# Splitting the transposed attention weights two key pairs at a time

## The edit

One ACT operation writes two adjacent slots of `pT_hi`, and one POOL operation two adjacent slots of `pT_lo`; each counts two on its semaphore, and waits for the second of the two pairs. In ACT's order the pairs are now 0-1, 2-3, then two exponentials, 4-5, `q_hi`, two exponentials, 6-7; before, pairs 5 and 6 stood between `q_hi` and the second two exponentials, and 7 alone behind them.

```diff
 # POOL, probs_lo
-                wait(pool, "p_hi_done", n + 1)
-                pool.tensor_tensor(pT_lo[:, p, :].rearrange("p (i n) -> p i n", i=Q4),
-                                   pT[:, s % 2, g, :, t:t + 2, :].rearrange("p i t q -> p i (t q)"),
-                                   full(pT_hi[:, p, :]).rearrange("p (i n) -> p i n", i=Q4),
-                                   ALU.subtract).then_inc(sm["p_lo_done"], 1)
+                wait(pool, "p_hi_done", n + 2)
+                pool.tensor_tensor(pT_lo[:, p:p + 2, :].rearrange("p d (i n) -> p d i n", i=Q4),
+                                   pT[:, s % 2, g, :, t:t + 4, :].rearrange("p i (d t) q -> p d i (t q)", d=2),
+                                   full(pT_hi[:, p:p + 2, :]).rearrange("p d (i n) -> p d i n", i=Q4),
+                                   ALU.subtract).then_inc(sm["p_lo_done"], 2)
...
-                for p in range(2, PAIRS_KT):
+                for p in range(2, PAIRS_KT, 2):
                     probs_lo(n - 1, p)
                 probs_lo(n, 0)
-                probs_lo(n, 1)
...
 # ACT, probs_hi
-                wait(act, "pv_done", PAIRS_KT * w + p - RING + 1)
-                nc.scalar.activation(pT_hi[:, p, :].rearrange("p (i n) -> p i n", i=Q4),
-                                     pT[:, s % 2, g, :, t:t + 2, :].rearrange("p i t q -> p i (t q)"),
-                                     ACT.Copy).then_inc(sm["p_hi_done"], 1)
+                wait(act, "pv_done", PAIRS_KT * w + p - RING + 2)
+                nc.scalar.activation(pT_hi[:, p:p + 2, :].rearrange("p d (i n) -> p d i n", i=Q4),
+                                     pT[:, s % 2, g, :, t:t + 4, :].rearrange("p i (d t) q -> p d i (t q)", d=2),
+                                     ACT.Copy).then_inc(sm["p_hi_done"], 2)
...
-                for p in range(4):
-                    probs_hi(n - 1, p)
+                probs_hi(n - 1, 0)
+                probs_hi(n - 1, 2)
                 exps(n + 1, 0, 0)
                 exps(n + 1, 0, 1)
...
                 probs_hi(n - 1, 4)
                 q_hi(n + 2)
-                probs_hi(n - 1, 5)
-                probs_hi(n - 1, 6)
                 exps(n + 1, 1, 0)
                 exps(n + 1, 1, 1)
...
-                probs_hi(n - 1, 7)
+                probs_hi(n - 1, 6)
```

## What the kernel has to compute

```
q, k, v = (mxfp4_matmul(layernorm(x), codes, scales) + bias) per head
scores  = einsum('bqhd,bkhd->bhqk', q, k) / sqrt(128)
attn    = softmax(scores, axis=-1)
out     = einsum('bhqk,bkhd->bqhd', attn, v)      # then @ wo + bo, layernorm, residual
```

## Where the time went without the edit

| what | value |
|---|---|
| time, median of 3 | 2231.75 us (2230.28 to 2235.43) |
| profiled execution | 2240.79 us, its span 2239.1 us |
| PE busy | 2145.3 us, 96% |
| DVE / POOL / ACT busy | 77% / 69% / 63% |
| chain of work that ended last | PE 71%, SP's queue 12%, POOL 5%, DMA 4%, ACT 3%, DVE 3% |
| `pT_lo` on POOL (L385) | 1024 operations, mean 1299 ns |
| `pT_hi` on ACT (L771) | 1024 operations, mean 626 ns |

### One profiled run, no edit

The page is one execution under the profiler, slowest core; times in us unless marked ns, Lnnn a source line. Parts: engine busy times, 40 slices in busy tenths (PEclk is TensorE's granted clock), DMA queues, the critical chain, the costliest instruction groups (busy, mean ns, idle before and its releaser), DMA issues.

```text
span 2239.1 us, 38214 instructions
## 1 busy us (share of the span) xinstructions
PE 2145.3 (96%) x13996; PEld 1951.8 (87%) x13996; DVE 1722.2 (77%) x2525; ACT 1400.4 (63%) x2556; POOL 1546.8 (69%) x1330
## 2 busy tenths in 40 slices
PE   4899999999999999999999999999999999849998
PEld 3789999998989998989998999999998999838887
DVE  4787878787887878787878787878878787855553
ACT  1666767676766766676767676766766676624333
POOL 1476868687776867787868687777777686746333
PEclk9999999999999999999999999999999999969999
DMA  6576767677676766676767576776767676740000
GB/s 94 132 160 142 166 132 165 147 157 160 136 156 145 155 141 153 148 167 128 169 140 168 126 170 148 152 159 139 158 145 155 143 152 141 150 128 1 10 11 19
DMA packets 218524, 300.56 MB, mean 134 GB/s; under 512 B 44896, under 2 KB 87264, under 8 KB 218336
## 3 DMA queue, kind: packets, MB, share of 16 engines
q1 hardware_dynamic: 218336, 298.11, 61.4%
HBM read 27.43 MB, written 2.10 MB: 13 GB/s over the span
## 4 chain that ended last, share of the span: by engine, by line
PE 71%; SPq 12%; POOL 5%; DMA 4%; ACT 3%; DVE 3%; issue 2%; POOLq 0%; DVEq 0%; ACTq 0%
PE ps_s L474 13%; PE ps_s L475 13%; PE ps_s L476 13%; SPq L298 11%; PE ps_a L474 9%; PE ps_a L476 9%; PE ps_a L475 9%; POOL pT_lo L385 3%; DMA pT<-probs 2%; ACT pT_hi L771 2%; DMA acc<-in_L_attn_bo 1%; PE ps_a L713 1%; PE ps_a L716 1%; PE ps_a L715 1%; ACT probs L758 1%
## 5 line engine op out<-in xcount | busy, mean ns | idle before, releaser
L385 POOL TENSOR_TENSOR pT_lo<-pT,pT_hi 128x512 fp32r<-128x512 f32 x1024 | 1302.0, 1299 | 484.1 <-ACT pT_hi L771 482.1
L771 ACT ACTIVATE pT_hi<-pT 128x512 fp32r<-128x512 f32 x1024 | 601.6, 626 | 286.9 <-PE ps_a L476 183.9
L963 DVE TENSOR_REDUCE part_max<-ps_s 128x1 f32<-128x1024 f32 x512 | 615.9, 1217 | 125.1 <-PE ps_s L476 122.9
L982 DVE STREAM_TRANSPOSE probs<-probs 128x1024 f32<-128x1024 f32 x512 | 619.6, 1229 | 45.6 <-ACT probs L758 42.9
L758 ACT ACTIVATE probs<-ps_s,shift 128x1024 f32<-128x1024 f32 x512 | 564.3, 1109 | 41.5 <-DVE shift L972 41.1
L474 PE MATMUL ps_a<-pT_hi,v_hi 128*128 128x256 f32 x2048 | 579.1, 283 | 4.9 <-POOL pT_lo L385 4.2
L476 PE MATMUL ps_a<-pT_hi,v_lo 128*128 128x256 f32 x2048 | 579.5, 283 | 0.0
L475 PE MATMUL ps_a<-pT_lo,v_hi 128*128 128x256 f32 x2048 | 579.4, 283 | 0.0
L474 PE MATMUL ps_s<-kT_hi,qT_hi 128*128 128x512 f32 x1024 | 407.9, 398 | 18.4 <-DVE kT_lo L1037 9.4
L474 PEld LDWEIGHTS ps_a<-pT_hi,v_hi 128*128 128x128 f32 x2048 | 390.9, 191 | 25.2 <-POOL pT_lo L385 5.0
L475 PE MATMUL ps_s<-kT_lo,qT_hi 128*128 128x512 f32 x1024 | 406.4, 397 | 0.0
(11 more groups left out here) (156 smaller groups left out, 3010.0 us busy)
## 6 DMA issues: line engine op xcount, KB each, us to landing
pT<-probs SPq DMA_DIRECT2D x2048, 128.0 KB, 2.5
pT<-in_L_attn_x SPq DMA_DIRECT2D x4, 512.0 KB, 5.6
codes<-in_L_attn_wk_codes SPq DMA_DIRECT2D x16, 128.0 KB, 2.4
scales<-in_L_attn_wk_scales SPq DMA_DIRECT2D x64, 32.0 KB, 3.2
acc<-in_L_attn_bo SPq DMA_DIRECT2D x1, 2048.0 KB, 31.5
codes<-in_L_attn_wo_codes SPq DMA_DIRECT2D x16, 128.0 KB, 2.4
scales<-in_L_attn_wo_scales SPq DMA_DIRECT2D x64, 32.0 KB, 1.9
x<-in_L_attn_x SPq DMA_DIRECT2D x4, 512.0 KB, 7.1
```

Of the source, the lines that this page charges most:

```text
L385: pool.tensor_tensor(pT_lo[:, p, :].rearrange("p (i n) -> p i n", i=Q4), pT[:, s % 2, g, :, t:t + 2, :].rearrange("p i t q -> p i (t q)"), ...
L771: nc.scalar.activation(pT_hi[:, p, :].rearrange("p (i n) -> p i n", i=Q4), pT[:, s % 2, g, :, t:t + 2, :].rearrange("p i t q -> p i (t q)" ...
L963: V.tensor_reduce(part_max[:, s % SLOTS, r, g:g + 1], ps_s[:, ring_of(s, NG2 * r + g), :], AX.X, ALU.max)\
L982: V.transpose(tile, tile).then_inc(sm["p_turned"], 1)
```

## Timing with the edit

Change in run time: +1.8%.

| | median, us | range, us | ratio to before (95% interval) |
|---|---|---|---|
| before | 2231.02 | 2228.64 to 2235.43 | |
| after | 2270.76 | 2268.09 to 2272.25 | 1.0175 (1.0155 to 1.0194) |

The change makes the kernel slower by 39.7 us. The profiled execution after took 2271.80 us, with a span of 2270.1 us.

What follows compares the result with a forecast made beforehand. PE was taken to bound the kernel; delayed query weights, 2.0 us in 11 to 13 heads, made 22 to 26 us, cut to 19 us for slack in some heads. Forecast 2251 us, range 2229 to 2272.

Steps and rivals of the forecast that it cites:

- PE bounds the kernel: Whole kernel: PE is busy for 2145.3 of 2239.1 us, so it sets the time.
- what is saved on ACT and POOL is off the path: ACT and POOL splits: savings don't shorten the kernel, as PE bounds it and neither engine is full.
- A grain of two: One split of two pairs: about 1.1 us on ACT and 2.55 us on POOL, little less than two old splits.
- SP starts about 1.5 us later in each half: SP's refill of the buffer: pairs 6 and 7 together end the low part near 1314.4, delaying SP about 1.5 us.
- the 0.3 us by which ACT was to start its last grain earlier: ACT's grain of pairs 6 and 7: perhaps 0.3 us earlier, as pairs 5 and 6 no longer precede the exponentials.
- In most halves that is hidden: SP's later start: claimed hidden in most halves, but not near the end of a head.
- A delay passes to PE nearly whole: Next head's query weights, near a head's end: 2.0 us in 11 to 13 heads, 22 to 26 us.
- The first grain adds 0.5 us per head: Pairs 0 and 1, ahead of the query weights: 1.1 us of ACT before POOL may start, against 0.64.
- The way to the other side: Exponentials finish earlier, turned blocks start SP sooner, PE's short waits vanish: near 2223 us; chance of faster 0.14.

## Afterwards

### Why the prediction was right in its direction and half the size

The forecast was 19 us slower, 2251 us; measured were 39.7 us, 2270.8 us, 1 us inside the upper end of the stated range.

The main cause: the change puts the last two splits of each half together and behind the second two exponentials, so the last low split ends 1.6 us later (2.2 against 0.6 us behind the last turned block), and SP, which may refill that buffer only then, starts that much later. With the kernel of before and only SP's start held back by about 1.4 us, it took 2252.4 us, 19.8 us more, with the same two waits of PE: for the next head's query weights, and for score slots, the space into which PE writes scores once the exponentials have read the last ones. Two smaller causes come on top. With POOL's low splits single again the changed kernel took 2263.4 us, 7.4 us less. By the traces that is mostly DVE: one of its operations in each head is held until a POOL split ends, for 2.0 us beside a split of two pairs, against 0.45 us before the change and 0.80 us in that run. With pairs 0 and 1 apart again it took 2265.1 us, 5.7 us less. The three make 32.9 of the 39.7 us; how they act together wasn't measured. With pairs 6 and 7 apart and back in their places, which undoes the late refill and that hold at once, it took 2239.1 us: 31.6 us came back.

Point by point:

- PE bounds the kernel, and what is saved on ACT and POOL is off the path: right. POOL was busy for 78 us less and ACT for 38 us less, and the kernel lost 39.7 us. A grain of two was forecast at about 1.1 and 2.55 us; it took 1.057 and 2.405 us.
- "SP starts about 1.5 us later in each half": right; 1.6 us in the half that was compared. Of the reasons given, the 0.3 us by which ACT was to start its last grain earlier didn't show against the turned blocks: it started 1.42 us ahead of the last turn's end in both compared halves. The order has its share without the size: with all splits single and only pair 6 moved behind the exponentials, the kernel took 2247.6 us, 16.2 us above before.
- "In most halves that is hidden", with nothing in the sum for other places than the query weights: this step failed. Most halves do hide it, but the late pT also reaches PE through ACT, whose exponentials stand behind its splits and free the score slots. PE's wait for them rose from 8.4 us in 6 places to 23.2 us in 35, 14.8 us that the sum left out. Of these, 7.3 us are of the kind that the late start makes: with SP alone held back this wait rose to 19.9 us. The other 7.5 us, 16 places, come from DVE's operation that waits for POOL's longer split, which was in no term either. ACT's order gave the first away: the splits of a half come first, and the exponentials follow, and before the change ACT already waited for the landing in 66 halves, 101.1 us.
- "A delay passes to PE nearly whole", 2.0 us in each of 11 to 13 heads through the query weights: the place was right, the size per head wasn't. In the profile that wait rose by 13.4 us in 15 heads, 0.9 us each; with SP alone held back by 1.4 us it rose by only 4.4 us. A likely reason, only argued, is that PE had been held in the same head already by the score slots and asked for the weights later. With these weights taken out of the late path 24.4 us came back, about the whole wait of 23.7 us, of which 10.3 us are older than the change. That the time still lies in the stated range is owed to the range's width: the path that was named cost less than forecast, and what was left out made up for that and more.
- The first grain adds 0.5 us per head: right in size. With pairs 0 and 1 apart again the 5.7 us are about 0.4 us for each of 15 heads.
- The last head, which prepares no query weights, lost some 4 us by the waits and was in no term. DVE's additions to the output sum `acc` there take up to 2.63 us, before up to 1.52 us, and those that start during a low split of POOL end 0.28 to 0.29 us behind it.
- The way to the other side was that the exponentials finish earlier and the turned blocks start SP sooner: the turned blocks weren't what SP waited for, neither before nor after.

Taken apart grain by grain, 31.6 us for the last and 5.7 us for the first leave 2.4 us for the two in between and for what they do together, less than the 4.2 us by which the changed kernel's own runs differ.

On what larger operations save: from 626 to 1057 ns for twice the columns ACT pays 0.84 ns for a column and 0.195 us per operation. The Trainium skill, "ScalarE: Activation LUTs", Rules for kernel authors, budgets about 0.3 us, for an operation whose bias is one value per partition, and 0.83 ns for an element. The slope agrees; the splits have no such bias, and their fixed part is smaller. For POOL, 1299 and 2405 ns give 2.16 ns for a column and 0.19 us per operation.

### What to carry to other kernels

Ask of every operation that is merged or moved which semaphore counts its end, and who is released by the last count: merging the last pieces of a tile delays the release of its buffer, and with it a transfer that may have no slack, while for merging the middle ones 2.4 us are left here, within the runs' spread. Then follow the late transfer through every engine in program order, since what stands behind it in each queue is late too, here the exponentials on ACT and the next head's weights on POOL. Work that doesn't need the late data is better put ahead of that wait: moving the query weights gave back 24.4 us in the changed kernel (on the kernel of before it wasn't tried). And look at the durations of the other engines' operations beside the merged ones: here DVE's grew, though nothing of its work was changed.

### What was not expected of the hardware

A DVE operation can wait for the end of a POOL operation that it has no data from. The low part of the value bias took, by the median, between 0.29 and 1.99 us in the kernels here, and each time ended 0.08 to 0.09 us behind the POOL split that was running when it started. It isn't so for all of DVE's work: in the changed kernel 457 row maxima started during a POOL operation, and they took 1.20 to 1.23 us.

How little slack there was surprised too: SP's 16 DMAs of a refill took 10.2 us in one half (from 1321.13 in the kernel with SP held back), about 0.64 us each, and a start 1.4 us later in most halves cost 19.8 us. The loss didn't go in proportion to the lateness: 1.26 us of it, with single splits, cost 16.2 us, and 1.6 us, in the changed kernel with pairs 0 and 1 apart, 34 us. In the latter the 16 waits behind DVE's held operation stand too.
